# A soft mixture of experts: the column maxima added on TensorE instead of subtracted on GpSimd, sums by four additions, expert weights loaded in pieces

**Trace summary.** How to read it: one execution, slowest core, us unless ns; L and a number is a source line. 1 busy time by engine, 2 the same in 40 slices (tenths; PEclk the granted TensorE clock), 3 DMA queues, 4 the chain that set the end, 5 groups by cost and what they waited for, 6 DMA issues and landing times.

```text
span 2205.0 us, 27563 instructions
## 1 busy us (share of the span) xinstructions
PE 1765.4 (80%) x8020; PEld 1078.1 (49%) x8020; DVE 1717.6 (78%) x2014; ACT 1158.3 (53%) x2789; POOL 1583.3 (72%) x860
## 2 busy tenths in 40 slices
PE   4089886888888842996899978787897699978998
PEld 3067732333333421775333347787444233338887
DVE  5223489999999950334899989999787599989998
ACT  2332286555555423223899963333457599963332
POOL 3735407999999664451799988663696599998992
PEclk9999998999999965998999999999899799999999
DMA  8123393455554211323633344431551633344442
GB/s 270 48 79 96 115 157 102 176 173 176 175 172 172 97 59 52 94 85 129 196 143 143 147 170 141 144 134 58 164 160 30 210 143 143 144 180 149 158 163 67
DMA packets 130137, 298.40 MB, mean 135 GB/s; under 512 B 13985, under 2 KB 69060, under 8 KB 121714
## 3 DMA queue, kind: packets, MB, share of 16 engines
q1 hardware_dynamic: 121842, 280.82, 39.2%
q0 software_dynamic: 8192, 16.30, 2.2%
HBM read 192.38 MB, written 105.25 MB: 135 GB/s over the span
## 4 chain that ended last, share of the span: by engine, by line
DVE 41%; PE 21%; issue 18%; POOL 9%; ACT 5%; DMA 2%; SPq 2%; another core or an unknown queue 1%; DVEq 1%; POOLq 0%; PEldq 0%; ACTq 0%; PEld 0%
DVE c_b L1594 10%; PE ps L1835 5%; PE ps L1848 5%; DVE arena L1552 5%; DVE arena L1598 5%; DVE arena L1558 4%; DVE arena L1550 4%; PE ps L1982 3%; DVE arena L1491 2%; POOL arena L625 2%; POOL arena L650 2%; POOL slot_inputs L576 2%; SPq L504 1%; DVE stats L1220 1%; DVE c_phiT L1491 1%
## 5 line engine op out<-in xcount | busy, mean ns | idle before, releaser
L2143 PE MATMUL ps<-arena 128*128 128x128 f32 x2048 | 258.4, 288 | 42.1 <-DVE arena L1598 41.3
L658 POOL TENSOR_TENSOR arena<-arena 128x864 f32<-128x864 f32 x128 | 210.1, 1642 | 105.9 <-DVE arena L1550 103.0
L2143 PEld LDWEIGHTS ps<-arena 128*128 128x128 f32 x2048 | 248.3, 202 | 54.7 <-DVE arena L1598 47.7
L2061 PE MATMUL ps<-c_phiT,arena 128*128 128x512 f32 x512 | 247.5, 608 | 31.9 <-DVE arena L1552 31.3
L2070 PE MATMUL ps<-arena 128*128 128x512 f32 x512 | 252.7, 617 | 13.9 <-POOL arena L650 13.9
L650 POOL TENSOR_TENSOR arena<-arena 128x1024 f32<-128x1024 f32 x128 | 246.6, 1928 | 0.0
L1594 DVE TENSOR_REDUCE c_b<-arena 128x128 f32<-128x2048 f32 x64 | 239.4, 3740 | 5.1 <-ACT arena L1007 5.1
L588 POOL DMA_INDIRECT token_outputs<-arena x128 | 124.3, 971 | 154.0 <-DVE arena L1381 116.3
L679 POOL TENSOR_TENSOR XN<-XN,arena 128x2048 f32<-128x2048 f32 x32 | 171.1, 5350 | 77.4 <-DMA XN<-logit_rows 77.3
L1598 DVE TENSOR_TENSOR arena<-arena,c_b 128x2048 f32<-128x2048 f32 x64 | 198.1, 3097 | 0.0
L964 ACT ACTIVATE arena<-arena 128x32 f32<-128x32 f32 x640 | 195.8, 311 | 0.0
(11 more groups left out here) (238 smaller groups left out, 3713.6 us busy)
## 6 DMA issues: line engine op xcount, KB each, us to landing
arena<-input_gates SPq DMA_DIRECT2D x128, 512.0 KB, 3.8
logit_rows<-arena SPq DMA_DIRECT2D x128, 512.0 KB, 2.6
arena<-logit_rows SPq DMA_DIRECT2D x32, 1024.0 KB, 4.9
XN<-logit_rows SPq DMA_DIRECT2D x32, 1024.0 KB, 4.9
arena<-value_rows SPq DMA_DIRECT2D x32, 512.0 KB, 5.2
arena<-slot_inputs SPq DMA_DIRECT2D x32, 258.0 KB
arena<-in_L_ffn_w SPq DMA_DIRECT2D x32, 256.0 KB
arena<-token_outputs SPq DMA_DIRECT2D x16, 512.0 KB, 8.1
```

The source lines that it names most:

```text
L2061: ins = pe.matmul(pbank(2 * h + c), xts[:, r // 2, :], phiT[:, at:at + CHUNK], start=True, stop=True)
L2143: ins = pe.matmul(token_bank(s, t)[:, P * at:P * (at + 1)], Ec[t % RING][:, j, :], Yt[:, j, :], start=(j == 0), stop=(j == ST - 1))
```

**Old kernel.**

| what | value |
|---|---|
| time, median of 3 | 2204.71 us (2203.64 to 2205.09) |
| the profiled execution | 2206.89 us, span 2205.0 us, granted clock 0.944 |
| PE, DVE, POOL, ACT busy | 80%, 78%, 72%, 53% of the span |
| chain that ended last | DVE 41%, PE 21%, issue 18%, POOL 9%, ACT 5% |
| L1594, the sums: 64 | 239.4 us busy, 3740 ns each |
| L1598, `weigh`: 64 | 198.1 us busy, 3097 ns each |
| L679, GpSimd's subtraction: 64 in two rows | 171.1 and 181.1 us busy, 5350 and 5668 ns each |
| L2143, `combine`: 2048 | 258.4 us busy, 42.1 us idle before |
| L1616, `slot_scale`: 4 | 5002 ns each |
| first combine stage, 1300 to 1500 us | 26 sums by L1594, granted clock 0.86 to 0.96 |
| second combine stage, 2040 to 2140 us | 16 sums by L1594, granted clock 1.00 |

**Computes.**

```python
logits = (jnp.einsum('tzd,ed->tze', x, phi_w) + phi_b).reshape(t, z, n, p)
D = jax.nn.softmax(logits, axis=3)
C = jax.nn.softmax(logits, axis=2)
X_tilde = jnp.einsum('tznp,tzd->npd', D, x)
...                                     # clip, normalise, tanh
Y_tilde = jnp.einsum('npd,ndH->npH', X_tilde, expert_w) + expert_b[:, None, :]
Y = jnp.einsum('tznp,npH->tzH', C, Y_tilde)
```

**Patch.** GpSimd no longer touches the combine stage. VectorE splits the negated maxima into a bf16 part and a bf16 remainder, TensorE transposes them once, ScalarE copies them to SBUF; for each tile four bf16 matmuls against a constant 0/1 matrix write the negated maxima over the four PSUM banks, and the transposes of the stored logits accumulate onto them. The sum over 16 squares is four additions in place of one strided reduction. The expert weights are loaded in 16 pieces and 4 broadcasts, one after every third store, and the first two tiles of logits are loaded in the course of the gather stage. Constants for this are loaded and built at the start.

```diff
             def soft(s):                                      # SyncE
-                sp_.dma_start(We, a["L1_ffn_expert_w"].rearrange("n d h -> d n h")).then_inc(sem("we"), 16)
                 ebs = a["L1_ffn_expert_b"].rearrange("(s j) h -> j s h", j=EPT)
-                for j in range(EPT):
-                    sp_.dma_start(eb[PSLOT * j:PSLOT * (j + 1), :, :], ebs[j].partition_broadcast(PSLOT))\
-                        .then_inc(sem("we"), 16)
-                for u in range(UNITS):
-                    sp_.wait_ge(sem("Lc"), UNITS * s + u + 1)
-                    sp_.dma_start(lrows[...], Lc[:, u % RING, :]).then_inc(sem(f"got{u % RING}"), 16)
-                for t in range(TILES):
+                def expert_weights(i):
+                    if i < ST:
+                        sp_.dma_start(We[:, EPT * i:EPT * (i + 1), :],
+                                      a["L1_ffn_expert_w"][EPT * i:EPT * (i + 1), :, :].rearrange("n d h -> d n h")).then_inc(sem("we"), 16)
+                    elif i < ST + EPT:
+                        j = i - ST
+                        sp_.dma_start(eb[PSLOT * j:PSLOT * (j + 1), :, :], ebs[j].partition_broadcast(PSLOT)).then_inc(sem("we"), 16)
+                def load_rows(t):
                     ...
                     sp_.dma_start(Lt[q], lrows[P * t:P * (t + 1), :]).then_inc(sem(f"row_in{q}"), 16)
+                for u in range(UNITS):
+                    sp_.wait_ge(sem("Lc"), UNITS * s + u + 1)
+                    sp_.dma_start(lrows[...], Lc[:, u % RING, :]).then_inc(sem(f"got{u % RING}"), 16)
+                    if u % 3 == 2:
+                        expert_weights(u // 3)
+                    if u == UNITS // 2 + PER_BATCH:
+                        load_rows(0)
+                        load_rows(1)
+                for t in range(2, TILES):
+                    load_rows(t)
...
             def soft(s, k, beside=None):                      # GpSimd
-                pool.wait_ge(sem("mx"), s + 1)
-                for t in range(TILES):
-                    rows = Lt[t % len(Lt)].rearrange("p (n q) -> p n q", q=PSLOT)
-                    pool.wait_ge(sem(f"row_in{t % len(Lt)}"), loaded_rows(s, t))
-                    pool.tensor_tensor(rows, rows, mxC[0][:, t, :].unsqueeze(1).to_broadcast([P, NEXP, PSLOT]), ALU.subtract)\
-                        .then_inc(sem("Lm"), 1)
...
+                def copy_maxima(g):                           # ScalarE, ahead of slot_square(0)
+                    act.wait_ge(sem("mCT_ps"), 2 * s + g + 1)
+                    act.activation(mCT[:, 1024 * g:1024 * (g + 1)], pbank(2 + g).bitcast(BF16), ACT.Copy).then_inc(sem("mCT"), 1)
...
-                dve.tensor_tensor(mxC[0], mxC[0], mxC[1], ALU.max).then_inc(sem("mx"), 1)
+                chain(dve.tensor_tensor(mxC[0], mxC[0], mxC[1], ALU.max))
+                by_half = mxC[0].rearrange("p (h t) q -> p t h q", h=2)
+                chain(dve.tensor_scalar(mCs[:, :, :, 0:PSLOT], by_half, -1.0, None, ALU.mult))
+                for h in range(2):
+                    dve.scalar_tensor_tensor(mCs[:, :, h, PSLOT:2 * PSLOT], by_half[:, :, h, :], -1.0, mCs[:, :, h, 0:PSLOT],
+                                             ALU.mult, ALU.subtract).then_inc(sem("mCs"), 1)
...
                 def tree(t):
                     v = first + t
                     dve.wait_ge(sem("Ec"), 2 * (v + 1))
+                    if v:
+                        dve.wait_ge(sem("tree"), v)
+                    E = Ec[t % RING]
+                    chain(dve.tensor_tensor(sums8, E[:, 0:8, :], E[:, 8:16, :], ALU.add))
+                    chain(dve.tensor_tensor(sums8[:, 0:4, :], sums8[:, 0:4, :], sums8[:, 4:8, :], ALU.add))
+                    chain(dve.tensor_tensor(sums8[:, 0:2, :], sums8[:, 0:2, :], sums8[:, 2:4, :], ALU.add))
                     if t >= 2:
                         dve.wait_ge(sem("total"), v - 1)
-                    dve.tensor_reduce(part[t % 2], Ec[t % RING].rearrange("p a b -> p b a"), AX, ALU.add).then_inc(sem("tree"), 1)
+                    dve.tensor_tensor(part[t % 2], sums8[:, 0, :], sums8[:, 1, :], ALU.add).then_inc(sem("tree"), 1)
...
+                def turn_maxima():                            # TensorE, ahead of turn_logits(0)
+                    pe.wait_ge(sem("mCs"), 2 * (s + 1))
+                    pe.wait_ge(sem("Lc"), UNITS * (s + 1))
+                    for g in range(2):
+                        for j in range(8):
+                            ins = pe.transpose(pbank(2 + g).bitcast(BF16)[:, P * j:P * (j + 1)],
+                                               mCs[:, 8 * g + j, :, :].rearrange("p h q -> p (h q)"), identb[:, :])
+                        ins.then_inc(sem("mCT_ps"), 1)
                 def turn_logits(t):
                     v = first + t
-                    pe.wait_ge(sem("Lm"), v + 1)
+                    h, at_m = t // (TILES // 2), P * (t % (TILES // 2))
                     if t == 0:
-                        pe.wait_ge(sem("Lc"), UNITS * (s + 1))
-                        pe.wait_ge(sem("mxC"), UNITS * (s + 1))
+                        pe.wait_ge(sem("mCT"), 2 * (s + 1))
+                    maxima = mCT[:, at_m:at_m + P].unsqueeze(1).to_broadcast([P, 4, P])
                     for p in range(2):
                         if t:
                             pe.wait_ge(sem("Ec"), 2 * v + p - 1)
+                        for k in range(2):
+                            pe.matmul(pbank(2 * p + k), half_rows_of[:, h, :], maxima, start=True, stop=False)
+                        if p == 0:
+                            pe.wait_ge(sem(f"row_in{t % len(Lt)}"), loaded_rows(s, t))
                         for j in range(8):
                             at = 8 * p + j
-                            ins = pe.transpose(pbank(2 * p + j // 4)[:, P * (j % 4):P * (j % 4 + 1)],
-                                               Lt[t % len(Lt)][:, P * at:P * (at + 1)], ident[:, :])
+                            ins = pe.matmul(pbank(2 * p + j // 4)[:, P * (j % 4):P * (j % 4 + 1)],
+                                            Lt[t % len(Lt)][:, P * at:P * (at + 1)], ident[:, :],
+                                            start=False, stop=(j % 4 == 3), is_transpose=True)
                         ins.then_inc(sem("LT"), 1)
```

More of the change, by code:

```diff
@@ L135, in build @@
         row32 = sb("row32", [96, 32], BF16)
+        identb = sb("identb", [P, P], BF16)
+        half_rows_of = sb("half_rows_of", [P, 2, P], BF16)
         onesb = sb("onesb", [P, P], BF16)
@@ L182, in build @@
         loads[1].append((row32_f, a["k_row32"]))
+        halves_f = cut([2, PSLOT])
+        loads[1].append((halves_f, a["k_row_halves"]))
         cut = Cut()
@@ L283, in build @@
         Lt.append(cut([SOFT]))
+        mCT = cut([TOKENS // 2], BF16)
+        mCs = b2[:, :, :].rearrange("p a b -> p (a b)").bitcast(BF16).rearrange("p (t h q) -> p t h q", h=2, q=2 * PSLOT)
+        sums8 = slotX[:, 0:8 * P].rearrange("p (a b) -> p a b", b=P)
         XN_flat = XN[:, :, :].rearrange("p a b -> p (a b)")
@@ L500, in soft @@
             def soft(s):
-                sp_.dma_start(We, a["L1_ffn_expert_w"].rearrange("n d h -> d n h")).then_inc(sem("we"), 16)
                 ebs = a["L1_ffn_expert_b"].rearrange("(s j) h -> j s h", j=EPT)
-                for j in range(EPT):
-                    sp_.dma_start(eb[PSLOT * j:PSLOT * (j + 1), :, :], ebs[j].partition_broadcast(PSLOT))\
-                        .then_inc(sem("we"), 16)
-                for u in range(UNITS):
-                    sp_.wait_ge(sem("Lc"), UNITS * s + u + 1)
-                    sp_.dma_start(lrows[P * (u // 2):P * (u // 2 + 1), HW * (u % 2):HW * (u % 2 + 1)], Lc[:, u % RING, :])\
-                        .then_inc(sem(f"got{u % RING}"), 16)
-                for t in range(TILES):
+                def expert_weights(i):
[6 more added lines that the diff above has]
+                def load_rows(t):
                     q = t % len(Lt)
@@ L524, in soft @@
                     sp_.dma_start(Lt[q], lrows[P * t:P * (t + 1), :]).then_inc(sem(f"row_in{q}"), 16)
+                for u in range(UNITS):
+                    sp_.wait_ge(sem("Lc"), UNITS * s + u + 1)
+                    sp_.dma_start(lrows[P * (u // 2):P * (u // 2 + 1), HW * (u % 2):HW * (u % 2 + 1)], Lc[:, u % RING, :])\
+                        .then_inc(sem(f"got{u % RING}"), 16)
+                    if u % 3 == 2:
[5 more added lines that the diff above has]
+                    load_rows(t)
             soft(0)
@@ L1017, in inverse_sum @@
                     act.activation(Rz[t % len(Rz)], lnz, ACT.Exp, scale=-1.0).then_inc(sem("Rz"), 1)
+                def copy_maxima(g):
+                    act.wait_ge(sem("mCT_ps"), 2 * s + g + 1)
+                    act.activation(mCT[:, 1024 * g:1024 * (g + 1)], pbank(2 + g).bitcast(BF16), ACT.Copy).then_inc(sem("mCT"), 1)
+                copy_maxima(0)
+                copy_maxima(1)
                 slot_square(0)
@@ L1339, in derive @@
```

(13 more changed lines are left out.)

**Estimate beforehand.** It took waits for stores to bound the gather stage and VectorE, afterwards TensorE, the combine tiles. Loads -29, second mixture +12, first -9 and heads -14 gave -40 us: 2165 us, range 2146 to 2188.

**Outcome.** The kernel now needs 3.8% less time.

The changed kernel takes 2120.65 us (median of 8 runs, 2118.68 to 2123.26) against 2204.7 us before: ratio 0.962, 95% interval 0.961 to 0.963, 84 us faster. The prediction was 2165 us, 2146 to 2188; the sign was right, the gain twice as large. The profiled execution took 2117.5 us, with a span of 2115.7 us.

A forecast was written before the change was run, and what follows sets the result against it.

The forecast's parts named there:

- The loads: Start of both gather stages: loads in pieces between the logit stores free nearly all of ScalarE's 31.5 us wait, -29 us.
- TensorE sets the pace afterwards: Combine stage tiles: VectorE needs some 4.5 us, TensorE more, so TensorE bounds a tile at about 7.05 us.
- What its tile costs: TensorE's combine-stage tile: 6.1 us plus 0.9 to 1.2 for products; second mixture +12 us, first -9 us.
- VectorE falls below TensorE: Combine stage tiles: product about 2.2 us without GpSimd, four additions about 2.3, so VectorE needs some 4.5 us.
- The heads: Start of both combine stages: slot scaling shrinks, early tiles skip GpSimd's queue, less 4 us for maxima; -7 us each, -14.
- The tails: End of each combine stage, from its last exponential to the next stage or kernel end; the prediction had no term.
- The strongest way to the other side: Combine stages: bf16 products or accumulating transposes at f32 price, tile 8.5 us, about 2237 us; slower had chance 0.08.

**Why the prediction fell short.**

The main cause of the measured 84 us is that the maxima are no longer subtracted on GpSimd. With the loads in pieces alone the kernel takes 2166.3 us; with TensorE adding the maxima besides, and the strided reduction still in place, 2122.4 us: 44 us. The loads in pieces bring 34 us alone, and 29 us are lost when they alone are undone. The four additions bring the remaining 6 us or so, little more than the noise.

**The loads: right.** The prediction took ScalarE's 31.5 us of waiting for stores as lying on the path and asked for -29 us. The gather stages became 10.5 and 21.2 us shorter.

**TensorE sets the pace afterwards: right. What its tile costs: wrong, and this is the step that failed.** The prediction added the lengths of TensorE's groups in the timeline, 2.24 us for total and transposes and 3.84 us for the combine, to 6.1 us, and put 0.9 to 1.2 us of products on top, 7.05 us a tile. The length of a group of matmuls contains the time that its last one needs to run through, and where groups follow each other without a wait that time is covered by the next: 31 starts of 0.112 us and the 0.275 us that one combine instruction takes make 3.75 us, and the group after the change is 3.74 us long. By the distance from start to start, in both traces, a combine instruction costs 112 ns and a transpose 109, so the old work is 34 x 0.112 + 16 x 0.109 = 5.55 us. A bf16 product of 512 columns costs 216 ns, not the 0.30 us of busy time per instruction that was taken, which holds the same tail (76.2 us over 256 in the trace after, again 0.30), so four add 0.86 us. The sum is 6.41 us, and the tile in the trace is 6.40. Issuing the products twice made each tile 0.864 us longer and the kernel 51 us, which confirms both the pace and the price. With 0.64 us too much on some 56 tiles, the prediction lost 36 us here. It expected the second mixture's tiles to become 12 us slower, and they became 5.4 us faster; it gave the first mixture's 9 us, and they gained 33.1, in part because they had taken 7.7 us each before (216.3 us for 28) and not the 7.5 assumed. The Trainium skill, in "TensorE: Matmul & The Clock Gate", "Back-to-back issue gap", says that the spacing of matmuls in a stream is what matters for sustained throughput. The traces agree in that, but not in its figure for a stream of 512 columns, about 131 ns: here the products start 216 ns apart.

**VectorE falls below TensorE: right, and by enough that the four additions hardly matter.** The prediction saw that the product would fall to 2.2 us without GpSimd, and it is 2.29; the four additions take 2.63 us where it put 2.3. Before, 53 of the 64 products met a subtraction and took 3.27 us in place of 2.28, 52 us in all. In the first mixture of the kernel before, sums and products took 3.73 us each and the layer norm's statistics came on top, all on the path, with VectorE busy for 215.9 of 216.3 us. After the change these lie under TensorE's time. Even with the reduction of 3.7 us put back, both stretches of tiles keep their 183.2 and 180.6 us.

**The heads: wrong.** The prediction gave 14 us to the first tiles, because VectorE's scaling of the slots would shrink from 5 us to 1.2, less about 4 us for the maxima. The scaling did shrink, to 1.22 us each, and it had been on the path: of the chain that ended last in the first head before, it was 8.3 us (start us, us, what):

```profile
1301.90 2.72 DVE arena L1616
...
1306.19 5.55 DVE arena L1616
```

Yet the first combine comes 31.9 and 31.5 us after the clipping, against 31.8 and 31.8 before. In the second head after the change, the chain runs through ScalarE's copies of the maxima and through TensorE:

```profile
1891.98 1.95 ACT arena L1035 x2
...
1896.76 1.73 PE ps L2139 x4
...
1907.66 5.02 PE ps L2207 x128
```

In the first head TensorE's products with the expert weights began 18.2 us after the clipping and took 8.1 us before, waiting in their midst for the second scaling. After, they take 5.4 us but begin at 21.2 us, since the maxima's transposes and copies and the first products of the maxima stand ahead of them in TensorE's fixed order. So they end at 26.4 us before and at 26.5 after: what the scaling gave, the maxima took.

**The tails: left out.** They became 8.7 and 8.0 us shorter. Before, TensorE stood still for 5.78 us ahead of the last total and then ran three combines in 13.3 us, the first 6.6 us of it at a granted clock of 0.61; after, it waits 0.80 us and needs 10.9 us for the same instructions at 1.00 (first the kernel before, then the changed one):

```profile
2188.83 0.80 PE L2131 MATMUL ps<-c_b,c_same_p 128*128 128x128 f32 x2 [5.78 <-DVE c_b L1594]
...
2189.41 13.32 PE L2143 MATMUL ps<-arena 128*128 128x128 f32 x96
```

```profile
2102.21 0.46 PE L2182 MATMUL ps<-c_b,c_same_p 128*128 128x128 f32 x2 [0.80 <-ACT c_b L1031]
...
2102.50 10.88 PE L2194 MATMUL ps<-arena 128*128 128x128 f32 x96
```

That the 14 us wrongly given to the heads and the 16.7 us of the tails nearly cancel is luck.

**The strongest way to the other side did not come.** Products at the price of f32 ones, 0.6 us each, would have cost 2.4 us a tile; they start 216 ns apart.

**What to carry to other kernels.**

Where an engine would become the new limit, take its price from the distance between starts in a stretch where it runs without a wait; the lengths of pipelined groups overstate it. In these traces a VectorE operation with two inputs in SBUF that began under GpSimd's subtraction was held until that one ended (106 of 107), so moving GpSimd's part to a third engine can shorten VectorE's work too. Turning a one-input reduction into two-input additions can then be a loss as long as GpSimd stays: here the same additions took 6 us off the kernel without GpSimd and put 118 us on it with GpSimd (2166.3 to 2284.4 us). Large loads of what is needed late belong between the small stores that a ring of buffers waits for: put ahead of them again, they cost 29 us here.

**What the hardware showed that was not expected.**

- The hold is complete, not a sharing: with the subtraction back on GpSimd and the additions kept, a fourth addition of 0.29 us that met a subtraction took 3.86 us on average (13 of 64), and those 11 that began under one ended 0.15 us after it. In the kernel before, 48 products began under a subtraction, 0.69 to 6.38 us into it, and all 48 ended 2.15 us after it. Of the 107 additions and products in the two traces that began under a subtraction, one ended ahead of it.
- After TensorE had stood still for 5.78 us at the end of the kernel before, the granted clock was 0.61 for the next 6.6 us (1.2 GHz for part of it) and 1.00, 2.4 GHz, for the 7.0 us after that. The three combines took 13.3 us, 2.4 us more than the same three after the change at 1.00.
- A reduction of 2048 columns that reads with a stride of 512 bytes takes 3.68 us alone, where one of 1024 contiguous columns takes 1.18 in the same kernel: 1.8 against 1.15 ns a column. A stride alone does not explain it: the maxima over the experts, 1024 columns read from PSUM with a stride of 128 bytes, take 1.21 us. The cause stays open.
